# Selective scan on Trainium2: four of sixteen products with C go from VectorE to ScalarE and GpSimd

### Which function is being tuned?

```python
def step(h, inp):
    ut, dt, bt, ct = inp
    dA = jnp.exp(dt[..., None] * A)
    h = dA * h + (dt * ut)[..., None] * bt[:, :, None, :]
    y = jnp.sum(h * ct[:, :, None, :], axis=-1)
    return (h, y)
...
out_y = _selective_scan(xs, delta, A, Bs, Cs)
out_y = out_y + Ds.reshape(K, DI)[None, :, :, None] * xs
...
y = out_y[:, 0] + inv_y[:, 0] + wh_y + invwh_y
```

### What does the change do?

States 9 to 12 are left out of VectorE's products. For these, ScalarE copies `states` to `prod` after the exponential of the fourth unit of the next state, and GpSimd multiplies the copy by C in place, after g of unit 4m + 14 for state m. TensorE waits for that multiplication before it adds these products, and adds some products one or two units later. GpSimd's loop over the two images is unrolled. Two steps of ScalarE move by one or two units.

```diff
-    PLUS_AT = (12, 20, 26, 34)
+    PLUS_AT = (12, 20, 26, 36)
...
-    PRODUCTS_AT = {51: (0, 1), 52: (2, 3), 53: (4, 5), 54: (6, 7), 55: (8, 9), 56: (10,), 57: (11,), 58: (12,), 59: (13,),
-                   61: (14,)}
+    PRODUCTS_AT = {51: (0, 1), 52: (2, 3), 53: (4, 5), 54: (6, 7), 55: (8,), 56: (9,), 57: (10,), 58: (11,), 60: (12,),
+                   61: (13, 14)}
+    BY_GPSIMD = (9, 10, 11, 12)
+    TIMES_AFTER = 14
-    A_AT = 54
+    A_AT = 55
...
 # TensorE
                         for m in PRODUCTS_AT.get(i, ()):
+                            if m in BY_GPSIMD:
+                                pe.wait_ge(times_done, t * len(BY_GPSIMD) + (BY_GPSIMD.index(m) + 1))
                             add_product(m, False)
...
 # ScalarE, after the exponential of unit i
+                        if k == 3 and n - 1 in BY_GPSIMD:
+                            act.wait_ge(h_used, t * U + (NK * n + USED))
+                            act.wait_ge(p_done, t * NS + (slot_freed(n - 1) + 2 + ADDED))
+                            act.activation(prod[:, (n - 1) % PR], states[:], ACT.Identity).then_inc(c_done, 1)
...
 # GpSimd, after g of unit i
-            with pool.Fori(0, NB) as b:
+            for b in range(NB):
...
+                            m = (i - TIMES_AFTER) // NK
+                            if m in BY_GPSIMD and i == NK * m + TIMES_AFTER:
+                                pool.wait_ge(c_done, t * NS + (m + 2))
+                                pool.tensor_tensor(blocks(prod[:, m % PR]), blocks(prod[:, m % PR]),
+                                                   ct[:, b, m, :].unsqueeze(2).to_broadcast([P, BLOCKS, P]),
+                                                   ALU.mult).then_inc(times_done, 1)
...
 # VectorE, after the recurrence of unit i
-                            if k == 1:
+                            if k == 1 and n - 1 not in BY_GPSIMD:
```

More of the change, by code:

```diff
@@ L351, in scan, with slot_freed @@
     ADDED = NS
+    def slot_freed(n):
+        return n - PR if n >= PR else n - (NS - PR) if n < NS - PR else n - NS
     def turned(ap):
@@ L394, in scan @@
          summed, delta_ready, dtu_ready, exp_ready, g_ready, scanned, turned_back, h_used, c_done, p_done, d_ready, skipped,
-         a_made, y_evac, y_stored) = (
+         a_made, y_evac, y_stored, times_done) = (
              sems(f"scan_{n}") for n in ("wiped", "cleared", "const_loaded", "steps_loaded", "c_loaded", "c_turned", "c_ready",
@@ L398, in scan @@
                                          "dtu_ready", "exp_ready", "g_ready", "scanned", "turned_back", "h_used",
-                                         "c_done", "p_done", "d_ready", "skipped", "a_made", "y_evac", "y_stored"))
+                                         "c_done", "p_done", "d_ready", "skipped", "a_made", "y_evac", "y_stored",
+                                         "times_done"))
         block = ctx.enter_context(nc.Block())
@@ L676, in _ @@
             pool.sem_inc(g_ready, 1)
-            with pool.Fori(0, NB) as b:
+            for b in range(NB):
                 with pool.Fori(0, JT // 2) as pair:
                     for s in range(2):
-                        t = b * JT + pair * 2 + s
+                        t = pair * 2 + (b * JT + s)
                         for i in range(U):
@@ L684, in _ @@
                                 if k == 0:
-                                    pool.wait_ge(loaded[s], b * (16 * JT) + pair * 32 + 32)
+                                    pool.wait_ge(loaded[s], pair * 32 + (b * (16 * JT) + 32))
                                     pool.wait_ge(g_ready, t * U + 1)
@@ L718, in times_c @@
                                 c.unsqueeze(2).to_broadcast([P, BLOCKS, P]), ALU.mult).then_inc(c_done, 1)
-            def slot_freed(n):
-                return n - PR if n >= PR else n - (NS - PR) if n < NS - PR else n - NS
             v.memset(wdt[:].rearrange("p k d -> p (k d)"), 0.0).then_inc(wiped, 1)
```

### Where does the old version spend its time?

One profiled execution on the slowest core, in us unless ns is written; L12 is line 12 of the kernel. 1 busy time (PEld: TensorE's weight loads), 2 busy tenths in 40 slices (PEclk: granted clock), 3 DMA queues, 4 the chain that ended last, 5 costly groups with the idle time before them and its releaser, 6 DMA issues. The chain is left out here.

```text
span 7904.6 us, 82613 instructions
## 1 busy us (share of the span) xinstructions
PE 6386.9 (81%) x27562; PEld 3905.4 (49%) x27562; DVE 5696.3 (72%) x4670; ACT 4474.1 (57%) x4663; POOL 4240.3 (54%) x1818
## 2 busy tenths in 40 slices
PE   8996777777777777777777777989788889799998
PEld 3443555555556555555555554344344434345554
DVE  5545999999999999999999995411499489203551
ACT  1116777887777787777777773201388245003550
POOL 0005999999999999999999992200000068000000
PEclk9997898989998888899888998999899989899999
DMA  2111111111111111111111113101311100112112
GB/s 86 62 69 48 56 59 56 62 61 59 56 59 56 59 62 59 57 58 59 56 59 59 61 57 128 64 29 36 45 31 32 41 4 0 48 67 66 48 40 76
DMA packets 192734, 432.91 MB, mean 55 GB/s; under 512 B 70635, under 2 KB 75243, under 8 KB 192188
## 3 DMA queue, kind: packets, MB, share of 16 engines
q1 hardware_dynamic: 192396, 428.64, 16.8%
HBM read 341.15 MB, written 87.43 MB: 54 GB/s over the span
## 5 line engine op out<-in xcount | busy, mean ns | idle before, releaser
L700 POOL TENSOR_TENSOR scan_g<-scan_b_row,scan_dtu 128x1024 f32<-128x1024 f32 x1536 | 3590.1, 2379 | 273.8 <-PE scan_states L475 259.9
L636 ACT ACTIVATE scan_dA<-scan_delta,scan_a_par 128x1024 f32<-128x1024 f32 x1536 | 1711.2, 1118 | 321.4 <-DVE scan_g L711 297.3
L711 DVE TENSOR_TENSOR_SCAN scan_dA<-scan_dA,scan_g 128x1024 f32<-128x1024 f32 x768 | 1755.8, 2286 | 163.8 <-ACT scan_dA L636 162.1
L711 DVE TENSOR_TENSOR_SCAN scan_g<-scan_dA,scan_g 128x1024 f32<-128x1024 f32 x768 | 1744.2, 2271 | 92.0 <-ACT scan_dA L636 92.0
L475 PE MATMUL scan_states<-scan_ident,scan_g 128*128 128x128 f32 x6144 | 988.6, 314 | 948.6 <-DVE scan_prod L717 933.9
L475 PEld LDWEIGHTS scan_states<-scan_ident,scan_g 128*128 128x128 f32 x6144 | 826.4, 163 | 1163.3 <-issue 1123.0
L597 ACT ACTIVATE scan_back<-scan_dA 128x1024 f32<-128x1024 f32 x769 | 786.2, 1022 | 490.9 <-DVE scan_dA L711 479.7
L475 PE MATMUL scan_states<-scan_ident,scan_back 128*128 128x128 f32 x6144 | 918.1, 299 | 127.2 <-ACT scan_back L597 127.1
L475 PEld LDWEIGHTS scan_states<-scan_ident,scan_back 128*128 128x128 f32 x6144 | 805.2, 156 | 366.8 <-ACT scan_back L597 236.9
L690 POOL TENSOR_TENSOR scan_dtu<-scan_delta,scan_xc 128x1024 f32<-128x1024 f32 x96 | 252.3, 2628 | 671.6 <-ACT scan_delta L594 666.9
L1500 DVE TENSOR_REDUCE att_top<-att_ps_s 128x1 f32<-128x1024 f32 x320 | 390.8, 1221 | 245.1 <-PE att_ps_s L1401 211.4
(11 more groups left out here) (196 smaller groups left out, 8331.8 us busy)
## 6 DMA issues: line engine op xcount, KB each, us to landing
scan_b_row<-xdbl_dram SPq DMA_DIRECT2D x384, 512.0 KB, 3.6
scan_xc<-xc_dram SPq DMA_DIRECT2D x25, 512.0 KB, 3.1
y_dram<-scan_yt SPq DMA_DIRECT2D x25, 512.0 KB, 5.5
z_dram<-pin_zt SPq DMA_DIRECT2D x24, 512.0 KB, 2.7
xc_dram<-pin_xc SPq DMA_DIRECT2D x24, 512.0 KB, 4.0
out_y<-y_dram SPq DMA_DIRECT2D x4, 3072.0 KB, 10.6
out_z<-z_dram SPq DMA_DIRECT2D x4, 3072.0 KB, 11.8
proj_o<-o SPq DMA_DIRECT2D x8, 1536.0 KB, 6.6
```

The costliest lines, as they stand in the source:

```text
L636: act.activation(dA[i % 2][:], delta[:, s, k], ACT.Exp, scale=a_par[:, s, k * NS + n:k * NS + n + 1]).then_inc(exp_ready, 1)
L700: pool.tensor_tensor(turned(unit) if k % 2 else plain(unit), plain(b_row[:, n % 2]), plain(dtu[:, k]), ALU.mult).then_inc(g_ready, 1)
L711: v.tensor_tensor_scan(x if k % 2 else y, x, y, 0.0, ALU.mult, ALU.add).then_inc(scanned, 1)
```

### How fast was the old version?

| | before |
|---|---|
| median of 3 runs, us | 7913.14 (7908.06 to 7916.74) |
| profiled execution, its own time, us | 7906.38 |
| profiled execution, span, us | 7904.6 |
| busy of the span: TensorE, VectorE, ScalarE, GpSimd | 81%, 72%, 57%, 54% |
| VectorE's products with C | x360 and x25, mean 1.21 us |
| busy in 2000 to 3000 us: TensorE, VectorE, ScalarE, GpSimd, us | 742.5, 948.6, 784.0, 938.6 |

### What was predicted before the run?

GpSimd was taken as the bound: 169.6 us of work plus 2 idle make 171.6 us a tile against 171.3, 7 us more over 24 tiles; the stage's end gains 8 to 12, so no change: 7908 us, range 7868 to 7952.

### Did it help?

Change in run time: +1.7%.

The change makes the kernel slower by 1.7%, some 131 us:

| | before | after |
|---|---|---|
| median, us | 7910.6 | 8041.5 (8040.2 to 8046.3) |
| ratio to before, 95% interval | | 1.0167 (1.0153 to 1.0181) |
| profiled execution, its own time, us | 7906.4 | 8046.3 |
| its span, us | 7904.6 | 8044.5 |
| VectorE busy, 2000 to 4000 us | 1895.0 | 1787.6 |

What follows compares the result with a forecast made beforehand.

Steps and rivals of the forecast that it cites:

- The four products leave VectorE, 4.8 us a tile: Scan stage, VectorE: four products of 1.21 us go, so VectorE would need about 166.5 us a tile instead of 171.3.
- ScalarE's copies cost about 1 us each, and only make VectorE wait for the next exponential: Scan stage, ScalarE: four copies a tile, each after an exponential; some of VectorE's saving goes into waiting for the next exponential.
- GpSimd becomes the bound: Scan stage: four multiplications bring GpSimd from 160.1 to 169.6 us a tile, above VectorE's 166.5; it still idles about 2 us.
- The multiplication costs 2.37 us, like an addition in place: GpSimd's four multiplications a tile: each taken as the nearest row, an addition of the same size, so 9.5 us a tile.
- VectorE waits for GpSimd at the turn of the tile: At the tile's turn: GpSimd loses roughly 16 us on VectorE at units 50 to 62 and dtu, so VectorE waits.
- The end of the stage gains 8 to 12 us: End of the scan stage: some 8 to 12 us gained, as GpSimd no longer leads VectorE by so much.
- The strongest way to slower: GpSimd's multiplication costs 2.63 us and it idles 3: tile 173.6 us, 55 us more, 7960 us; slower given chance 0.31.

### Why the forecast of no change was wrong

The forecast was 7908 us, between 7868 and 7952; the changed kernel took 8041.5, and the kernel before 7910.6.

The main cause: four times in each of 24 tiles, ScalarE's copy gives the PSUM tile `states` back to TensorE later than VectorE's product did. (A tile has 64 units; unit 4n + k is state n in direction k.) At the first of the four, TensorE could start 5.6 us after the recurrence of unit 41 began, before it was 3.5 us, and it ran behind from there to unit 57. With no work moved at all, and only VectorE's own four products one unit later (TensorE started 5.7 us after that recurrence), the kernel took 8038.2 us against 7906.7 of the kernel before beside it. With the copy one unit earlier and nothing else changed the kernel took 7885.7 us instead of 8041.5; that copy gave `states` back even earlier than VectorE's product had, 0.2 us before that recurrence began.

- *The four products leave VectorE, 4.8 us a tile.* The size is borne out. With these products cut to 8 of 1024 elements and nothing put in their place, the kernel took 7799.9 us against 7908.8: 109 us, 4.5 a tile. That run also gave `states` back 1.0 us earlier or more, so its gain is not VectorE's time alone.
- *ScalarE's copies cost about 1 us each, and only make VectorE wait for the next exponential.* The duration was right (1.00 us), the consequence was not, and this is the step that failed. The sum took VectorE's need as 171.3 - 4.8 = 166.5 us and had no term for who waits for the copy's end. TensorE does, before it may write the next state: it waited 156 us in 2,000 for the copies. The forecast had read VectorE's waits and GpSimd's, where the wait of TensorE for VectorE's product, 449.7 us in 2,000 before, was the longest wait of one compute engine for another. In total this wait hardly grew, as 314.6 us for VectorE's product were left beside the 156; what counts is where in the tile it stands. It could seem harmless, as TensorE was busy only 74% of the time; but from unit 42 on TensorE also adds the last terms of the next tile's delta, the skip term and fifteen products, and there the 2 us are not made up for. VectorE paid 3.7 us at unit 50, where ScalarE stood waiting for TensorE's sum and its exponential came late, and 2.9 us at unit 57, where its product waited for TensorE. Between the late and the early copy lie 154 us with GpSimd's multiplications and 149 us without.
- *GpSimd becomes the bound.* Not in the changed kernel: it still waited 115.5 us in 2,000 for TensorE, about 10 us a tile, because the late handover held back its ring as well (7.6 us at once). With the copy one unit earlier it was close to that: busy 1959 of 2,000 us, a tile of 170.6 us where 171.6 had been forecast.
- *The multiplication costs 2.37 us, like an addition in place.* It took 1.90 us, so GpSimd's work was 160.1 + 4 x 1.9 = 167.7 us a tile, not 169.6.
- *VectorE waits for GpSimd at the turn of the tile.* Right, and the forecast named the place: 2.9 us a tile in state 0 of the next tile, though GpSimd was not the bound. Without the multiplications the changed kernel took 7962.6 us, and its excess over the kernel before fell from 131 to 54 us.
- *The end of the stage gains 8 to 12 us.* It gained 5: before, the last recurrence began 13.8 us after GpSimd began its last g, and in the changed kernel 8.8 us after it.
- *The strongest way to slower* was put at 7960 us with GpSimd as its cause. The time was 81 us beyond it, and the forecast did not have the late handover. GpSimd was a cause, but with 77 us the smaller one.

From one run to the next the way from before to after is this: -109 us with the four products cut short on VectorE, +14 with ScalarE's copies in their place one unit earlier than in the change and no multiplication on GpSimd, +149 with these copies at the place of the change, +77 with the multiplications: +131 us. What makes up the 14 us was not tried. The 149 us are the step from an early handover to a late one; the step from the old handover to one about as late, with no work moved, cost the 132 us above.

The Trainium skill, "Perfetto Trace Analysis", section "Optimizing Tensor Performance", says that independent groups of matmuls should go to different PSUM banks in turn, so that emptying one overlaps with filling the next. The trace agrees as far as it goes: here every state goes to the one tile `states`, and TensorE stood 5.7 us before and 7.7 us after until that tile was read out. A second tile was not tried.

### What carries over to other kernels?

When the engine that empties a PSUM tile changes, compare not only the durations of the two reads but when each one ends, counted from the same earlier instruction: the engine reads when the instruction's turn in its program comes, and here one unit of delay (2.2 to 2.7 us) four times a tile, with no work moved, cost 132 us. Look for that wait in the trace of before even if it belongs to an engine with time to spare, because spare time is an average and the stretch behind the wait may be the one where this engine is full. Work that other engines take over has to be judged at the place where it is put: the same copy one unit earlier turned +131 us into -23.

### What did the runs show of the hardware?

GpSimd's multiplication of 128 x 1024 in fp32, with C as the second operand repeated over 128 elements, took 1.90 us, where two full operands took 2.34 us by busy time over count (g) and 2.36 (the addition in place of another stage). The Trainium skill, "GPSIMD Engine Reference", section 3.1, says that an operation with two inputs is held by the one read port that both share. The shorter time would fit that if a repeated operand is read less often; no run here shows the port or how often it is read.

TensorE ran at half its clock behind its longest wait. Busy time, granted clock and DMA of three stretches of the changed kernel: the wait for the copy of state 9, the three units behind it, and the rest up to unit 57:

```profile
3096.70:3104.30 7.60, 0.00 (x0) 0.00 (x0) 7.53 (x4) 4.92 (x6) 2.06 (x1) 0.72 0.20 69
3104.40:3109.90 5.50, 5.29 (x24) 5.17 (x26) 5.34 (x3) 4.06 (x4) 3.54 (x2) 0.50 0.01 1
3110.00:3145.00 35.00, 28.97 (x197) 22.74 (x196) 28.09 (x14) 25.54 (x26) 35.00 (x17) 1.00 0.19 61
```

The columns are the stretch and its length, busy time (and count) of TensorE, its weight loads, VectorE, ScalarE and GpSimd, granted clock, DMA share and GB/s. A clock of 0.50 is the level of 1.2 GHz: a transposed unit took 1.9 us there, and 1.04 us at full clock. So this wait of TensorE cost it twice, as the work behind it began at half speed. The kernel before had that too (0.56 behind its wait of 5.7 us), so it made little of the difference of the two. Nor did the early copy avoid it: TensorE waited 2.0 us there and ran the first unit in 1.09 us, but it then waited 2.5 us for the next unit to be turned back, and the two units behind that took 1.97 and 1.92 us. Not every wait had this behind it: after the 3.3 us for the copy of state 11 a unit took 1.09 us.
